# The first head group of a causal attention held in float32 on chip, with its first pass moved into the projection stage

### Which function is being tuned?

```python
def chunked_attention(q, k, v, chunk_size, scale):   # in chunks of 64 queries
    ...
        scores = jnp.einsum('bhqd,bhkd->bhqk', qc, k) * scale
        causal_mask = k_pos[None, :] > q_pos[:, None]
        scores = jnp.where(causal_mask[None, None], -jnp.inf, scores)
        m = jnp.max(scores, axis=-1, keepdims=True)
        p = jax.nn.softmax(scores - m, axis=-1)
        oc = jnp.einsum('bhqk,bhkd->bhqd', p, v)
```

### What was edited?

A second set of weights (wqk0, bqk0), in which each head of group 0 has 32 rows, gives q and k of that group in float32 in qf and kf, four heads in four bands of 32 partitions. The split stage makes its score maxima itself: after the projections of each block, TensorE multiplies the four heads in four bands of rows, in float32, and VectorE reduces. After the last block the negated maxima are turned by four transposes for each 512 tokens and added to qf in a row where kf has ones; the modulation products stand between that last first pass and these transposes. Keys are evicted by ScalarE in place of VectorE, the two subtractions of the splitting go to GpSimd. Values are written straight into vg, which holds all 16 heads. The causal stage takes group 0's scores from qf and kf, starts with 16 units of group 1's first pass, and its loads now begin with group 1.

```diff
-
-        def blocks(eng):
-            for b in range(0, B):
-                for c in range(0, NBLK):
-                    yield b, c, b * NBLK + c
+        SAVES = 16 * 6
+
+        def tiles(i):
+            return [(t, c) for t in range(i * NTB, (i + 1) * NTB) for c in range(i + 1)]
+
+        def quads_before(i):
+            return sum(len(tiles(x)) for x in range(i))
+
+        NQUADS = quads_before(NBLK)
 
         with nc.Block() as block:
             @block.sync
                         sp.wait_ge(s_out, SAVES * i)
-                        load_group(sp, g, 0, i - 1, i, g["s_first"])
+                        load_group(sp, g, 1, i - 1, i, g["s_first"])
                     for h in range(2):
                         for p, sem in enumerate((s_c1, s_c2, s_c3)):
-                            if (h, p) == (1, 2):
-                                sp.wait_ge(s_ve, 2 * i + 2)
-                                sp.dma_start(g["v_dram"][c * NTB:(c + 1) * NTB].rearrange("t p e -> p t e"),
-                                             v[:, :, :, :].rearrange("p t h e -> p t (h e)")).then_inc(s_out, 16)
                             sp.wait_ge(sem, 2 * i + h + 1)
                             sp.dma_start(g["part_dram"][p, :, 2 * h:2 * h + 2, tok], part[:, p, 2 * h:2 * h + 2, :]).then_inc(s_out, 16)
                 sp.wait_ge(s_out, SAVES * NBLK)
                     ins.then_inc(s_var, 1)
 
+                def first_group(i):
+                    for x in range(2):
+                        pe.wait_ge(s_ve, 2 * i)
+                        for k in range(DK):
+                            ins = pe.matmul(p_v[x][:, :], wqk0[:, k, x, :], hn[:, k, :], start=(k == 0), stop=(k == DK - 1))
+                        ins.then_inc(s_p0, 1)
+
+                def all_groups(i, x):
+                    pe.wait_ge((s_fq, s_fk)[x // 2], 2 * i)
+                    pe.wait_ge(s_mx, 4 * quads_before(i))
+                    for k in range(DK):
+                        ins = pe.matmul(p_x[x][:, :], wqk[:, k, x, :], hn[:, k, :], start=(k == 0), stop=(k == DK - 1))
+                    ins.then_inc(s_px, 1)
+
+                def project_values(i, n):
+                    pe.wait_ge(s_f0, i + 1)
+                    pe.wait_ge(s_fk, 2 * i)
+                    pe.wait_ge(s_mz, i + 1)
+                    for q in range(2):
+                        t = 2 * n + q
+                        for k in range(DK):
+                            ins = pe.matmul(p_v[n][:, q * D:(q + 1) * D], hn[:, k, t * P:(t + 1) * P], wv[:, k, :],
+                                            start=(k == 0), stop=(k == DK - 1))
+                    ins.then_inc(s_pv, 1)
+
+                def first_pass(i):
+                    pe.wait_ge(s_fq, 2 * i + 2)
+                    pe.wait_ge(s_fk, 2 * i + 2)
+                    for q, (t, c) in enumerate(tiles(i)):
+                        c0, c1 = NB * c, min((t + 1) * P, NB * (c + 1))
+                        for j in range(4):
+                            own = slice(32 * j, 32 * j + 32)
+                            pe.wait_ge(s_mx, max(0, 4 * (quads_before(i) + q - 1) + j + 1))
+                            pe.matmul(p_x[j][:, 0:c1 - c0], qf[own, t * P:(t + 1) * P], kf[own, c0:c1], start=True, stop=True,
+                                      tile_position=(32 * j, 0)).then_inc(s_s1, 1)
+
                 mean(0)
                 variance(0)
                 pe.wait_ge(s_x, g["start_loaded"])
-                for b, c, i in blocks(pe):
+                for i in range(NBLK):
                     pe.wait_ge(s_hn, i + 1)
+                    first_group(i)
                     for x in range(4):
                         if x == 2 and i + 1 < NBLK:
                             mean(i + 1)
-                        pe.wait_ge(s_fe, 4 * i)
-                        for k in range(DK):
-                            ins = pe.matmul(p_x[x][:, :], wqk[:, k, x, :], hn[:, k, :], start=(k == 0), stop=(k == DK - 1))
-                        ins.then_inc(s_px, 1)
+                        all_groups(i, x)
                     for n in range(2):
-                        pe.wait_ge(s_ve, 2 * i)
-                        for q in range(2):
-                            t = 2 * n + q
-                            for k in range(DK):
-                                ins = pe.matmul(p_v[n][:, q * D:(q + 1) * D], hn[:, k, t * P:(t + 1) * P], wv[:, k, :],
-                                                start=(k == 0), stop=(k == DK - 1))
-                        ins.then_inc(s_pv, 1)
+                        project_values(i, n)
                     if i + 1 < NBLK:
                         variance(i + 1)
+                    first_pass(i)
 
                 pe.wait_ge(s_xc, 2 * NBLK)
                 mod_products(pe, p_mean, g["wmod0"], g["c"], range(4, 12))
                 mod_products(pe, p_mean, g["wmod1"], g["c1"], range(12), 12).then_inc(s_mod, 1)
+
+                pe.wait_ge(s_dv, 2)
+                pe.wait_ge(s_ini, 4)
+                for h in range(2):
+                    pe.wait_ge(s_add, h)
+                    for x in range(4):
+                        ins = pe.transpose(p_var[:, x * P:(x + 1) * P], n3[:, 4 * h + x, :, :].rearrange("p j e -> p (j e)"), g["ident"][:, :])
+                    ins.then_inc(s_mt, 1)
...
+                def first_keys(i):
+                    act.wait_ge(s_p0, 2 * i + 2)
+                    act.activation(kf[:, i * NB:(i + 1) * NB], p_v[1][:, :], ACT.Identity, bias=bqk0[:, 1:2]).then_inc(s_mz, 1)
+
+                def keys(i, x):
+                    act.wait_ge(s_px, 4 * i + x + 1)
+                    act.wait_ge(s_c3, 2 * i)
+                    act.activation(f[:, x, :], p_x[x][:, :], ACT.Identity, bias=bqk[:, x:x + 1]).then_inc(s_fk, 1)
+
+                def first_part(i, h):
+                    own = slice(2 * h, 2 * h + 2)
+                    act.wait_ge(s_out, SAVES * i)
+                    act.wait_ge((s_fq, s_fk)[h], 2 * i + 2)
+                    act.activation(part[:, 0, own, :], f[:, own, :], ACT.Copy).then_inc(s_c1, 1)
+
+                def second_part(i, h):
+                    own = slice(2 * h, 2 * h + 2)
+                    act.wait_ge(s_r1, 2 * i + h + 1)
+                    act.activation(part[:, 1, own, :], r1[:, own, :], ACT.Copy).then_inc(s_c2, 1)
+
+                def third_part(i, h):
+                    own = slice(2 * h, 2 * h + 2)
+                    act.wait_ge(s_r2, 2 * i + h + 1)
+                    act.activation(part[:, 2, own, :], r2[:, own, :], ACT.Copy).then_inc(s_c3, 1)
+
                 square(0)
                 root(0)
                 act.wait_ge(s_x, g["start_loaded"])
-                for b, c, i in blocks(act):
-                    act.wait_ge(s_out, SAVES * i)
-                    for h in range(2):
-                        own = slice(2 * h, 2 * h + 2)
-                        act.wait_ge(s_fe, 4 * i + 2 * h + 2)
-                        act.activation(part[:, 0, own, :], f[:, own, :], ACT.Copy).then_inc(s_c1, 1)
-                        if h == 0 and i + 1 < NBLK:
-                            square(i + 1)
-                        act.wait_ge(s_r1, 2 * i + h + 1)
-                        act.activation(part[:, 1, own, :], r1[:, own, :], ACT.Copy).then_inc(s_c2, 1)
-                        if h == 1 and i + 1 < NBLK:
-                            root(i + 1)
-                        act.wait_ge(s_r2, 2 * i + h + 1)
-                        act.activation(part[:, 2, own, :], r2[:, own, :], ACT.Copy).then_inc(s_c3, 1)
+                for i in range(NBLK):
+                    first_keys(i)
+                    first_part(i, 0)
+                    keys(i, 2)
+                    if i + 1 < NBLK:
+                        square(i + 1)
+                    keys(i, 3)
+                    first_part(i, 1)
+                    second_part(i, 0)
+                    if i + 1 < NBLK:
+                        root(i + 1)
+                    second_part(i, 1)
+                    third_part(i, 0)
+                    third_part(i, 1)
 
...
+                def rest(i, h):
+                    own = slice(2 * h, 2 * h + 2)
+                    pool.wait_ge(s_c1, 2 * i + h + 1)
+                    pool.wait_ge((s_fq, s_fk)[h], 2 * i + 2)
+                    pool.wait_ge(s_c2, 2 * i)
+                    pool.tensor_tensor(r1[:, own, :], f[:, own, :], part[:, 0, own, :], ALU.subtract).then_inc(s_r1, 1)
+
+                def last(i, h):
+                    own = slice(2 * h, 2 * h + 2)
+                    pool.wait_ge(s_c2, 2 * i + h + 1)
+                    pool.wait_ge(s_r1, 2 * i + h + 1)
+                    pool.wait_ge(s_c3, 2 * i)
+                    pool.tensor_tensor(r2[:, own, :], r1[:, own, :], part[:, 1, own, :], ALU.subtract).then_inc(s_r2, 1)
+
+                for i in range(NBLK):
+                    rest(i, 0)
+                    rest(i, 1)
+                    last(i, 0)
+                    last(i, 1)
 
...
```

(186 more changed lines are left out.)

40 lines of the change are left out of this document (18 added, 22 removed).

### Where does the old version spend its time?

How to read it: one execution, slowest core, us unless ns; L and a number is a source line. 1 busy time by engine, 2 the same in 40 slices (tenths; PEclk the granted TensorE clock), 3 DMA queues, 4 the chain that set the end, 5 groups by cost and what they waited for, 6 DMA issues and landing times. The chain is left out here.

```text
span 909.6 us, 11507 instructions; the slowest of 8 cores (899.6 to 909.6 us)
## 1 busy us (share of the span) xinstructions
PE 725.0 (80%) x3936; PEld 436.5 (48%) x3936; DVE 459.6 (51%) x1305; ACT 354.5 (39%) x805; POOL 95.8 (11%) x99
## 2 busy tenths in 40 slices
PE   4785679999887598987898782849798699889697
PEld 2353223343332477775554541323476475367374
DVE  0554958887324355566403736336685224677132
ACT  1330025556724333342113314234675332676241
POOL 0006000000000000000000000304331002432000
PEclk9885569999998799988599896969899699989799
DMA  8266990000004000000100004405000000000000
GB/s 206 85 201 111 160 212 2 2 2 2 2 0 139 1 1 1 1 1 3 47 1 0 1 1 119 142 3 194 1 1 2 0 1 1 1 1 2 1 0 30
DMA packets 29083, 38.23 MB, mean 42 GB/s; under 512 B 4648, under 2 KB 19368, under 8 KB 29024
## 3 DMA queue, kind: packets, MB, share of 16 engines
q1 hardware_dynamic: 28928, 37.38, 16.3%
q10 hardware_dynamic: 96, 0.10, 0.0%
HBM read 31.45 MB, written 5.92 MB: 41 GB/s over the span
## 5 line engine op out<-in xcount | busy, mean ns | idle before, releaser
L774 ACT ACTIVATE ca_pt<-ca_p_s 128x512 f32<-128x512 f32 (+3 forms) x192 | 79.3, 496 | 99.0 <-PE ca_p_s L678 82.0
L659 PE MATMUL ca_p<-ca_ks,ca_qs 96*128 96x512 bf16 (+3 forms) x152 | 52.8, 372 | 17.1 <-DVE ca_mp L791 6.2
L791 DVE CUSTOM_DVE_ANT_0 ca_p<-ca_p,g_band 128x256 f32<-128x256 f32 (+3 forms) x98 | 47.2, 511 | 13.8 <-PE ca_p L659 11.3
L675 PE MATMUL ca_p_s<-ca_qs,ca_ks 99*128 99x512 bf16 (+3 forms) x192 | 52.2, 342 | 2.4 <-DMA ca_qs<-ca_mt 2.2
L1589 ACT ACTIVATE g_Y<-g_X,lo_nm,lo_rn 128x256 f32<-128x256 f32 x80 | 46.9, 591 | 0.0
L659 PEld LDWEIGHTS ca_p<-ca_ks,ca_qs 96*128 96x128 bf16 x152 | 14.5, 101 | 60.4 <-DVE ca_mp L791 27.4
L687 PE MATMUL ca_p_o<-ca_pt,ca_vg 128*32 128x512 f32 (+3 forms) x384 | 42.4, 515 | 1.2 <-DVE ca_osb L817 0.6
L794 DVE TENSOR_REDUCE ca_mp<-ca_p 128x1 f32<-128x512 f32 x54 | 35.4, 682 | 11.1 <-PE ca_p L659 10.8
L2295 DVE SCALAR_TENSOR_TENSOR ml_hh<-ml_p_a,g_ml_vec,ml_ge 128x320 f32<-128x320 f32 x24 | 13.2, 551 | 51.5 <-ACT ml_ge L2261 51.5
L1477 PE MATMUL lo_p_s<-lo_kt,lo_qt 64*128 64x256 f32 x160 | 25.8, 447 | 13.1 <-DVE lo_nm L1718 8.7
L2261 ACT ACTIVATE ml_ge<-ml_p_g,g_ml_vec 128x320 f32<-128x320 f32 x24 | 12.7, 527 | 54.1 <-PE ml_p_g L2225 54.1
(11 more groups left out here) (347 smaller groups left out, 1575.0 us busy)
## 6 DMA issues: line engine op xcount, KB each, us to landing
part_dram<-sp_part SPq DMA_DIRECT2D x12, 256.0 KB, 2.7
g_ml_w<-in_mlp_w_dram SPq DMA_DIRECT2D x2, 1536.0 KB, 14.4
ca_qs<-part_dram SPq DMA_DIRECT2D x18, 128.0 KB, 11.5
ca_ks<-part_dram SPq DMA_DIRECT2D x18, 128.0 KB, 12.3
v_dram<-sp_v SPq DMA_DIRECT2D x2, 1024.0 KB, 5.0
g_wmod<-in_wmod_dram SPq DMA_DIRECT2D x1, 1536.0 KB, 14.7
ca_vg<-v_dram SPq DMA_DIRECT2D x3, 512.0 KB, 16.6
g_ml_w<-in_mlp_w_dram SPq DMA_DIRECT2D x2, 768.0 KB, 14.9
```

What stands on the lines that cost most here:

```text
L659: pe.matmul(bank[:, 0:c1 - c0], qs[r][0:R0, j, t * P:(t + 1) * P], ks[r][0:R0, j, c0:c1], start=True, stop=True).then_inc(s_s1, 1)
L675: ins = pe.matmul(p_s[j][:, c0:512], ks[u][0:R0 + 3, j, kt * P:(kt + 1) * P], qs[u][0:R0 + 3, j, n * 512 + c0:(n + 1) * 512], start=True, ...
L774: act.activation(pt[:, st % 2, j, c0:512], p_s[j][:, c0:512], ACT.Exp).then_inc(s_ex, 1)
L791: dve.tensor_tensor_reduce(bank[:, 0:c1 - c0], bank[:, 0:c1 - c0], band[:, 512 - (c1 - c0):512], 1.0, -3.0e38, ALU.add, ALU.max, mp[:, t, ...
```

### How fast was the old version?

| what | us |
|---|---|
| three timed runs, median (lowest to highest) | 912.42 (908.55 to 913.4) |
| the profiled execution, slowest core's device time | 911.53 |
| its span, core 2 (all cores 899.6 to 909.6) | 909.6 |
| busy in the span: TensorE / VectorE / ScalarE / GpSimd | 725.0 / 459.6 / 354.5 / 95.8 |
| mean granted TensorE clock, core 2 | 0.878 |

### Did it help?

New time over old: 1.0068, so slower.

| what | before | after |
|---|---|---|
| timed runs, median | 911.88 us | 918.46 us |
| ratio of after to before, 95% interval | | 1.0068 (1.0044 to 1.0091) |
| profiled execution, slowest core | 911.53 us | 918.92 us |
| its span | 909.6 us (core 2) | 916.9 us (core 7) |
| mean granted clock, that core | 0.878 | 0.882 |

The change makes the kernel slower by 0.68%, about 6 us.

What follows compares the result with a forecast made beforehand. The second pass's start was taken to decide: the split stage's serial work and a load wait move it from 122.1 to 127 to 128 us, 5 to 6 us later, with later work about the same; forecast 918 us, range 908 to 929.

Steps and rivals of the forecast that it cites:

- Block 1 of the split stage 12 us later: Split stage: block 1 starts 12 us late, from block 0's maxima 7.1, two projections at 1.9 each, larger weight load about 1.
- The quads of block 1, 17 us and 1 to 3 us of stalls, to about 96 us: Split stage: TensorE makes block 1's quads from 77 us, paced by VectorE, about 17 us plus 1 to 3 of bank stalls.
- Modulation products at 12.2 us or, at the lower clock, 17 us: Split stage, after block 1's quads: products cost 12.2 us, or 17 us at 0.21 us each, ending at about 111 us.
- "Some 11 us" of load wait at the start of the causal stage: Causal stage's first step waits some 11 us for group 1's second block, whose loads are issued only there.
- Float32 scores "may give back 1 to 2 us in group 0's steps": Group 0's second pass: float32 scores in four row bands may save 1 to 2 us; colder TensorE stretches may cost as much.
- TensorE's time was taken to be the same or less: From the second pass's start on, the steps carry about the same TensorE work as before.
- the sum had 5 to 6 us: Second pass starts near 127 to 128 us, 5 to 6 us later than before.
- The way to the other side: Group 1's load lands sooner, products keep the higher clock: second pass near 118 us, kernel 907 us; faster by over 0.5%: 0.14.

### Why the total was right and two of its steps were wrong

**The main cause.** The change makes the kernel slower because the split stage, which makes q, k and v, now has more work in a row than the causal stage behind it was spared. The new work is the first pass of group 0 (TensorE's scores of four heads side by side, in quads of four matmuls, and VectorE's maxima of them), two more projections a block, and the turning of the maxima; the 80 one-column modulation products stand behind the last quad, at TensorE's lower clock of 0.50. By the medians of the cores the causal stage starts at 118.8 us in place of 74.1, 44.7 us later. From its start to the first scores of the second pass, group 0's first pass, its load waits and the DMA of its maxima used to take 46.9 us, and now it is 9.0, 37.9 us less. The second pass starts 7.9 us later on the median core.

How much of it is the new first pass was measured by leaving it out, with a constant in place of the maxima: the causal stage then started 28.1 us sooner and the second pass 27.2 us sooner than in the changed kernel, and the kernel took 891.0 us against 913.7 of the kernel before on that chip, where the changed kernel stands at 1.0068 of it. So the new first pass costs about 28 us. The other 16.6 us of the later start are the rest of the change: 9.7 us ahead of the modulation products, 3.2 us in them, 3.7 us behind them. Its smaller parts, such as the keys on ScalarE, the subtractions on GpSimd and the values that no longer go through DRAM, were not measured one by one.

**Block 1 of the split stage 12 us later.** Right in sum, with two terms off by 1.6 and 1.0 us against each other. Block 1's shifted input comes at 59.3 us in place of 48.2 on the slowest cores, and 12.1 us later core by core (median). The prediction added up 7.1 us for block 0's reductions, 3.8 for two projections and 1 for a larger weight load, which no row showed. The reductions took 8.7 us on the median core (8.5 on the slowest, from 50.8 to 59.3 us), and they began 3.8 us after the shift had its place before, not 4.8. The 1 us was right: block 0's own shifted input comes 1.0 us later on the median core.

**The quads of block 1, 17 us and 1 to 3 us of stalls, to about 96 us.** Right: 77.3 to 97.3 us.

**Modulation products at 12.2 us or, at the lower clock, 17 us.** Right, and at the upper end: 17.2 us at a granted clock of 0.50. The sum had taken their end at about 111 us, between the two, and the stage's start at 116; they ended at 114.5 us and the stage started at 119.2. They are a large term of the later start, but not one that a move repairs: put between the quads they gave back 4.2 us of the stage's start and the ratio fell to 1.0024; put ahead of the quads they gave nothing (1.0087), as the quads then ran at 0.50 from their start.

**"Some 11 us" of load wait at the start of the causal stage.** This step was wrong in its reason. The size was near: the first scores stand 9.3 us after the stage's start on the median core and 10.7 on the slowest. With that load issued at the end of the split stage it was still 8.8 us and the ratio 1.0066. VectorE's reductions of the 16 units of group 1, which stand ahead of the first step, end these 8.8 us; the load outlasted them by 0.5 us on the median core and by 1.8 on the slowest.

**Float32 scores "may give back 1 to 2 us in group 0's steps".** This step was wrong in sign. The stretch from the first scores to the turned maxima of group 1 went from 32.0 to 34.4 us, and with the scores in bf16 in the same bands it fell to 30.7 us, so that the float32 quad is the cause. Two things went the wrong way, and no run parts them. TensorE's time was taken to be the same or less, but the profile has it busy for 32.69 of 34.49 us in this stretch (core 7, granted clock 0.88) against 30.34 of 32.70 us before (core 2, 0.86). And ScalarE's start was not counted: the exponential starts when the quad is done, 1.16 us after it began, where the separate products before let it start after 0.42 us.

The page "TensorE: Matmul & The Clock Gate" of the Trainium skill, in the table under "Why this matters for your kernels", gives 3.07 times the throughput for four row bands of 32 rows and 512 columns. The trace agrees roughly. At a granted clock of 1.00 one of the two passes of a 512-column float32 product takes 0.47 us (1.88 us for four), so that four products one after the other would take 3.8 us by estimate, and the quad took 1.14 to 1.28: 2.9 to 3.3 times.

**The total.** 918 us was forecast and 918.46 measured, closer than the steps deserve; that is luck. The causal stage ends 11.3 us later on the median core, where the sum had 5 to 6 us. The part behind it, which the change does not touch, was 2.6 us shorter in the profiled run, with -9.1 to 5.2 us between the cores. Its cause stays open; in the five experiments that part had medians of 632.5 to 635.8 us, against 636.7 in the one profile of before. The way to the other side, a second pass that starts near 118 us with products at the higher clock, did not come about: in every kernel that was run the products were at 0.50 at least at their end. Even without the first pass ahead of them they took 15.4 us.

### What carries over to other kernels?

When work is moved from a stage that waits into the stage ahead of it, write down the program order of the engine that paces the new place: here reductions on VectorE stood between two blocks, and one-column products on TensorE behind them, and of the 28 us that the moved pass took, 27 came through to the start of the second pass. Before a load is called the wait, see what else ends at the same moment; here 16 reductions alone held the step for 8.8 of the 9.3 us that were put down to it. And when products are made to run side by side in the array, ask when their reader can start: here the four came together, 0.7 us later than the first of the separate ones had.

### What was not expected of the hardware?

TensorE was busy in 17.20 of 17.20 us with one-column float32 matmuls and its granted clock stayed at 0.50, the lower level of 1.2 GHz. Where they began above that level, the clock fell while they ran. With the products ahead of the quads, the mean was 0.64 in the first 5.7 us and 0.50 in the following 10 us, all of them busy. In the kernel before (core 2) the first 50 of the 80 matmuls ran at the higher clock and the rest at 0.50:

```profile
61.36:66.80 5.44, 5.44 (x50) 5.44 (x49) 3.92 (x7) 2.68 (x3) 0.00 (x0) 0.99 0.64 217
```

That is 0.11 us a matmul at 0.99 and 0.21 us at 0.50 (31 in 6.56 us), or 12.20 us for the 80, where the changed kernel pays 17.23. The wider float32 quads did not hold the clock either: in the changed kernel TensorE was busy in 13.30 of 13.30 us of them, from 84.00 to 97.30 us, at 0.50. The page "TensorE: Matmul & The Clock Gate" of the Trainium skill, in "Part 1: The HAM clock gate", says that "the default state is throttled, and activity releases the throttle". The trace does not agree if a busy TensorE is taken for activity: these stretches were busy throughout and stood at 0.50. What in these matmuls lets the clock fall was not tested.
